# Moving the second tower pair of a recommendation kernel from before the products to a later gap

## The chip, the cores and the metric

One core of a Trainium2 chip runs the kernel. The metric is device time in microseconds (us). One profiled execution gives the trace.

## The reference

For 1024 rows, 13 dense features and 7 sparse ones go through small two-layer towers to 32 values each. The 256 values are multiplied with each other in all pairs, and the 65,536 products go through a layer of 512 and a last layer of 1.

```python
dense_out = relu(dense_features @ dw1 + db1) @ dw2 + db2
gathered  = emb_tables[arange(7)[None, :], idx]          # idx: place of each id in the tokenizers
h = relu(einsum('bfe,feh->bfh', gathered, sw1) + sb1)
sparse_out = einsum('bfh,fho->bfo', h, sw2) + sb2
concat = concatenate([dense_out, sparse_out.reshape(B, -1)], axis=1)   # 1024 x 256
flattened = einsum('bi,bj->bij', concat, concat).reshape(B, -1)        # 1024 x 65536
logits = relu(flattened @ pw1 + pb1) @ pw2 + pb2
return sigmoid(logits).squeeze()
```

## The kernel before

The eight towers are worked as four pairs (pair 0 is dense and the first sparse feature), each in two halves of 512 rows; GpSimd gathers the embedding rows in the order of the features. The products with pw1 run in 129 steps of 256 product rows: VectorE sums the weights of (i, j) and (j, i), spreads and multiplies features, ScalarE rounds weights and products to a head, VectorE makes the tails, and TensorE adds three terms into all eight PSUM banks. Before the change the towers of pairs 0 and 1 come ahead of step 0. After step 3 four banks are parked in SBUF, and the towers of pairs 2 and 3 use these banks; then step 4 begins. Steps 0 to 3 need features of pair 0 only, which are put in place without memory; every later round of steps reads its features back from DRAM into `staged`, round 1 (steps 4 to 7) those of pair 1. The sync engine's queue issues weights and staging in program order: the weights of step 4, then the staging of round 1, which waits for the store of pair 1's features, then the weights of steps 5 to 7.

Of the kernel before, what the change touches and what calls it, by code (L numbers as in the profile page):

```python
# [35 lines left out]
def rec_kernel(nc, dense, sparse, tokens, emb, dw1, db1, dw2, db2, sw1, sb1, sw2, sb2, pw1, pb1, pw2, pb2, out):  # L36
# [7 lines left out]
    NH = B // HALF  # L44
    NT = N_HID // P
    PAIRS = (F + 1) // 2
# [15 lines left out]
    STEPS = sum(n for _, _, n in ROUNDS)  # L62
    SQUARES, LAST = STEPS - 2, STEPS - 1
    PARK_AFTER = BLOCK_STEPS
    N_EARLY = 2
    W_RING = 4
    CHUNK = 1000
    N_CHUNKS = CARD // CHUNK
# [4 lines left out]
    with ExitStack() as ctx:  # L73
# [192 lines left out]

        def tower_bank(p, h):

            return 2 * p + h

        block = ctx.enter_context(nc.Block())

# [92 lines left out]
        def _(act):  # L365
# [29 lines left out]
            def tower_hidden(pieces):  # L395
                for p, h in pieces:
                    act.wait_ge(transposed, NH * p + h + 1)
                    nc.scalar.copy(tower_in_t[:, p, cols(h)], psum[:, tower_bank(p, h), :]).then_inc(in_t_ready[h], 1)  # L398
                for p, h in pieces:
                    act.wait_ge(layer1_done, NH * p + h + 1)  # L400
                    nc.scalar.activation(hidden[:, p, cols(h)], psum[:, tower_bank(p, h), :], ACT.Relu,  # L401
                                         bias=bias1[:, p:p + 1]).then_inc(hidden_ready[h], 1)
# [8 lines left out]
            def store_features(p):  # L411
                for h in range(NH):
                    act.wait_ge(feat_ready[h], p + 1)
                act.dma_start(feat_rows(64 * p, [[1, 64]]), feat[block_lanes(p), p // 2, :]
                              ).then_inc(feat_stored[p], 16)
# [16 lines left out]
                act.wait_ge(prod_ready, step + 1)  # L432
                nc.scalar.copy(x_head[:, parity, 0:tiles, :], prod[:, parity, 0:tiles, :]).then_inc(x_head_ready, 1)  # L433

            second = [(1, h) for h in range(NH)]
            tower_hidden(second)
            split_heads(0, 0, 0, w_summed, 1, reused=False)
            tower_features(second)
            store_features(1)
            for step in range(1, PARK_AFTER + 1):  # L440
                split_heads(step, step % 2, step % W_RING, w_summed, step + 1, reused=step >= 2)

            for n in range(4):
                act.wait_ge(bank_closed, n + 1)
                nc.scalar.copy(parked[:, n, :], psum[:, 4 + n, :]).then_inc(bank_parked, 1)
            tower_pieces(range(N_EARLY, PAIRS), range(NH))
            for p in range(N_EARLY, PAIRS):
                store_features(p)
            for step in range(PARK_AFTER + 1, 2 * W_RING):
                split_heads(step, step % 2, step % W_RING, w_summed, step + 1)  # L450
            with act.Fori(2, SQUARES // W_RING) as it:
                for slot in range(W_RING):
# [258 lines left out]
        @block.tensor  # L711
        def _(pe):

            pe.wait_ge(tok_checked, 1)
            pe.matmul(psum[0:1, 0, 0:1], tok_bad_any[:], ones[0:TOK_P, :], start=True, stop=True
                      ).then_inc(bad_summed, 1)
            pe.wait_ge(pool_consts, 5)
            pe.wait_ge(bad_ready, 1)
            pe.wait_ge(dense_placed, 1)
            pe.wait_ge(w1_loaded, 3 * 16)  # L720
            pe.wait_ge(w2_loaded, (F + 1) * 16)
            pe.wait_ge(w2_lane_ready, 2)

            def towers(pairs):

                pieces = [(p, h) for p in pairs for h in range(NH)]
                for p, h in pieces:
                    if h == 0:
                        pe.wait_ge(gathered[p], (1 if p == 0 else 2) * BT * 16)
                    if p >= N_EARLY:  # L730
                        pe.wait_ge(bank_parked, tower_bank(p, h) - 3)
                    for t in range(BT // NH):
                        slots = tower_in[:, h * BT // NH + t, 2 * p:2 * p + 2, :].rearrange("p s e -> p (s e)")
                        ins = pe.transpose(psum[:, tower_bank(p, h), t * P:(t + 1) * P], slots, ident[:])  # L734
                    ins.then_inc(transposed, 1)
                for p, h in pieces:
                    pe.wait_ge(in_t_ready[h], p + 1)
                    pe.matmul(psum[:, tower_bank(p, h), :], w1[:, p, :], tower_in_t[:, p, cols(h)],  # L738
                              start=True, stop=True).then_inc(layer1_done, 1)
                for p, h in pieces:  # L740
                    pe.wait_ge(hidden_ready[h], p + 1)
                    if p == 0:
                        for n in range(2):
                            pe.matmul(psum[:, SEED_BANK + 2 * h + n, :], w2_lane[:, n, :], hidden[:, 0, cols(h)],
                                      start=True, stop=True).then_inc(seed_done, 1)
                for p, h in pieces:
                    pe.matmul(psum[0:2 * S_OUT, tower_bank(p, h), :], w2[:, p, :], hidden[:, p, cols(h)],  # L747
                              start=True, stop=True).then_inc(layer2_done, 1)

            TERMS = ((w_head, x_head), (w_tail, x_head), (w_head, x_tail))  # L750

            def product(bank, term, parity, u, start=False, stop=False):

                nt, h = bank // NH, bank % NH
                w, x = TERMS[term]
                return pe.matmul(psum[:, bank, :], w[:, parity, u, nt * P:(nt + 1) * P], x[:, parity, u, cols(h)],  # L756
                                 start=start, stop=stop)

            def step_products(step, parity, fresh=()):

                pe.wait_ge(w_head_ready, step + 1)
                pe.wait_ge(x_head_ready, step + 1)
                for u in range(2):
                    for bank in range(8):
                        product(bank, 0, parity, u, start=bank in fresh and u == 0)
                pe.wait_ge(w_tail_ready, step + 1)
                for u in range(2):
                    for bank in range(8):
                        product(bank, 1, parity, u)
                pe.wait_ge(x_tail_ready, step + 1)  # L770
                for u in range(2):
                    for bank in range(8):
                        ins = product(bank, 2, parity, u)
                ins.then_inc(steps_done, 1)

            for p in range(N_EARLY):
                towers([p])
            for h in range(NH):
                pe.wait_ge(feat_ready[h], N_EARLY)
            pe.wait_ge(seeded, 2 * NH)  # L780
            step_products(0, 0, fresh=range(8))
            for step in range(1, PARK_AFTER - 1):
                step_products(step, step % 2)

            step, parity = PARK_AFTER - 1, (PARK_AFTER - 1) % 2
            pe.wait_ge(w_tail_ready, step + 1)
            pe.wait_ge(x_tail_ready, step + 1)
            for bank in END_ORDER:
                for term in range(3):
                    for u in range(2):  # L790
                        ins = product(bank, term, parity, u, stop=bank >= 4 and term == 2 and u == 1)
                if bank >= 4:
                    ins.then_inc(bank_closed, 1)
            ins.then_inc(steps_done, 1)
            towers(range(N_EARLY, PAIRS))
            for h in range(NH):
                pe.wait_ge(feat_ready[h], PAIRS)
            step_products(PARK_AFTER, PARK_AFTER % 2, fresh=range(4, 8))
            step_products(PARK_AFTER + 1, (PARK_AFTER + 1) % 2)
            with pe.Fori(PARK_AFTER // 2 + 1, SQUARES // 2) as it:  # L800
                for parity in range(2):
                    step_products(it * 2 + parity, parity)
            step_products(SQUARES - 1, (SQUARES - 1) % 2)

            pe.wait_ge(w_tail_ready, SQUARES + 1)
            pe.wait_ge(x_tail_ready, SQUARES + 1)
            for bank in END_ORDER:
                for term in range(3):
                    product(bank, term, SQUARES % 2, 0)
            pe.wait_ge(w_tail_ready, LAST + 1)  # L810
            pe.wait_ge(x_tail_ready, LAST + 1)
            for bank in END_ORDER:
                for parity, u in ((SQUARES % 2, 1), (LAST % 2, 0)):
                    for term in range(3):
                        ins = product(bank, term, parity, u, stop=parity == LAST % 2 and term == 2)
                ins.then_inc(bank_done, 1)

            for h in range(NH):
                pe.wait_ge(score_step, 2 * NT - NH + h + 1)
                pe.matmul(psum[0:1, 4 + h, :], ones[:], score[:, h, :], start=True, stop=True).then_inc(logits_done, 1)  # L820
# [22 lines left out]
```

## Time and profile before

| What | Value |
|---|---|
| time, median of 3 runs | 1483.06 us (1476.51 to 1484.22) |
| profiled execution: time of its span | 1473.6 us |
| PE busy | 1429.7 us (97%), in tenths 2, 7, 8, then 9 in all slices |
| VectorE busy | 1221.6 us (83%) |
| ScalarE busy | 395.3 us (27%) |
| GpSimd busy | 75.2 us (5%), all in the first three of 40 slices |
| DMA moved | mean 105 GB/s; 141 GB/s in the busiest slice |
| chain that ended last | PE 93%, POOL 5%, issue 2% |
| store of one pair's features, issue to landing | 3.1 us |

A slice is a fortieth of the span, 36.8 us. The chain is followed back from the last instruction, at each step to what released it. PE is TensorE, DVE VectorE, ACT ScalarE, POOL GpSimd, SP the sync engine.

### The profile page before, as it was taken

To read this page: it belongs to the slowest core of one execution; us is meant where nothing else is said; L and a number is where in the kernel's file an instruction comes from. 1 tells how busy PE (TensorE), PEld (TensorE's weight loads), DVE (VectorE), ACT (ScalarE), POOL (GpSimd) and SP (SyncE) were. 2 spreads that over 40 slices of the span, in tenths; PEclk is the share of its full clock that TensorE was granted. 3 is DMA by queue.
4 is the path that set the end of the run, shared out by engine and by line. 5 is a ranking of instruction groups with operands and counts; after the bars stand their busy time and mean duration, and the time that the engine had idled before them with its cause. 6 is when DMAs were issued, how large, how long until landed. Compare 5 with 4: busy or idle time off the path is not lost.

```text
span 1473.6 us, 16091 instructions
## 1 busy us (share of the span) xinstructions
PE 1429.7 (97%) x6246; PEld 1170.6 (79%) x6246; DVE 1221.6 (83%) x1068; ACT 395.3 (27%) x297; POOL 75.2 (5%) x67
## 2 busy tenths in 40 slices
PE   2789999999999999999999999999999999999999
PEld 1567888888888888888888888888888888888887
DVE  1867898888898888888888887988889888889894
ACT  1333223223222232222322222223222232222223
POOL 6860000000000000000000000000000000000000
PEclk9999999999999999999999999999999999999999
DMA  4424332422424333233332233322333323324320
GB/s 141 134 84 129 127 130 85 135 93 87 140 85 130 98 114 103 96 101 99 114 111 89 92 107 114 106 93 87 117 110 101 98 85 116 110 95 135 123 77 1
DMA packets 66337, 154.39 MB, mean 105 GB/s; under 512 B 11793, under 2 KB 11793, under 8 KB 66322
## 3 DMA queue, kind: packets, MB, share of 16 engines
q1 hardware_dynamic: 63070, 151.34, 32.5%
q0 software_dynamic: 1792, 1.84, 0.6%
q10 hardware_dynamic: 1460, 1.05, 0.3%
q8 instruction: 4, 0.07, 0.0%
q14 instruction: 11, 0.09, 0.0%
HBM read 153.14 MB, written 1.05 MB: 105 GB/s over the span
## 4 chain that ended last, share of the span: by engine, by line
PE 93%; POOL 5%; issue 2%; ACT 0%; DMA 0%; DVE 0%; POOLq 0%; DVEq 0%
PE psum L756 92%; POOL tower_in L359 5%; PE psum L738 0%; PE psum L747 0%; DMA tower_in<-in_L_rec_emb_tables,row 0%; POOLq L73 0%; ACT result L476 0%; PE psum L734 0%; PE psum L820 0%; POOL rank_i L341 0%; DVEq L508 0%; DVE tower_in_t L706 0%; ACT hidden L469 0%; ACT hidden L401 0%; POOL w L339 0%
## 5 line engine op out<-in xcount | busy, mean ns | idle before, releaser
L756 PE MATMUL psum<-x_head,w_head 128*128 128x512 f32 x2056 | 491.9, 389 | 2.9 <-ACT feat L407 2.1
L756 PE MATMUL psum<-x_head,w_tail 128*128 128x512 f32 x2056 | 491.7, 389 | 0.0
L756 PE MATMUL psum<-x_tail,w_head 128*128 128x512 f32 x2056 | 491.7, 389 | 0.0
L756 PEld LDWEIGHTS psum<-x_head,w_head 128*128 128x128 f32 x2056 | 385.7, 188 | 84.6 <-ACT feat L407 4.6
L756 PEld LDWEIGHTS psum<-x_head,w_tail 128*128 128x128 f32 x2056 | 385.9, 188 | 80.2
L756 PEld LDWEIGHTS psum<-x_tail,w_head 128*128 128x128 f32 x2056 | 385.9, 188 | 80.2
L431 ACT CAST w_head<-w_ij 128x1024 fp32r<-128x1024 f32 x129 | 135.0, 1047 | 990.5 <-PE psum L756 933.1
L606 DVE STREAM_SHUFFLE prod<-cur 128x1024 f32<-128x1024 f32 x254 | 332.0, 1359 | 0.0
L619 DVE TENSOR_TENSOR w_tail<-w_ij,w_head 128x1024 fp32r<-128x1024 f32 x129 | 157.7, 1222 | 192.5 <-ACT w_head L431 192.5
L624 DVE TENSOR_TENSOR x_tail<-prod,x_head 128x2048 fp32r<-128x2048 f32 x129 | 294.1, 2280 | 8.7 <-ACT x_head L433 8.7
L612 DVE TENSOR_TENSOR prod<-prod,cur 128x2048 f32<-128x2048 f32 x127 | 291.7, 2297 | 0.4
L433 ACT CAST x_head<-prod 128x2048 fp32r<-128x2048 f32 x129 | 245.4, 1902 | 20.2 <-DVE prod L612 20.1
L600 DVE TENSOR_TENSOR w_ij<-w_ij,w_ji 128x1024 f32<-128x1024 f32 x127 | 156.1, 1229 | 1.8 <-DVE cur L592 1.3
L359 POOL DMA_INDIRECT tower_in<-in_L_rec_emb_tables,row x56 | 72.5, 1295 | 24.1 <-issue 16.8
L734 PE MATMUL psum<-ident,tower_in 128*128 128x128 f32 x32 | 6.0, 351 | 31.6 <-DMA tower_in<-in_L_rec_emb_tables,row 31.6
L734 PEld LDWEIGHTS psum<-ident,tower_in 128*128 128x128 f32 x32 | 4.9, 182 | 33.0 <-issue 21.6
L592 DVE COPY cur<-staged 128x2048 f32<-128x2048 f32 x16 | 19.6, 1227 | 6.1 <-DVE x_tail L624 6.0
L398 ACT COPY tower_in_t<-psum 128x512 f32<-128x512 f32 x7 | 3.9, 587 | 41.7 <-PE psum L734 41.7
L577 DVE COPY tower_in_t<-psum 128x512 f32<-128x512 f32 x1 | 0.7, 691 | 16.8 <-PE psum L734 16.8
L738 PE MATMUL psum<-tower_in_t,w 128*128 128x512 f32 x16 | 12.6, 944 | 0.0
L747 PE MATMUL psum<-hidden,w 128*64 128x512 f32 x16 | 7.5, 598 | 1.7 <-ACT hidden L401 1.7
L738 PEld LDWEIGHTS psum<-tower_in_t,w 128*128 128x128 f32 x16 | 4.3, 292 | 5.1 <-issue 3.6
(49 smaller groups left out, 57.2 us busy)
## 6 DMA issues: line engine op xcount, KB each, us to landing
w_ij<-in_L_rec_pw SPq DMA_DIRECT2D x257, 256.0 KB
w_ji<-in_L_rec_pw SPq DMA_DIRECT2D x127, 512.0 KB
staged<-features_dram SPq DMA_DIRECT2D x16, 512.0 KB
staged<-features_dram SPq DMA_DIRECT2D x64, 128.0 KB
features_dram<-feat ACTq DMA_DIRECT2D x4, 256.0 KB, 3.1
tower_in<-in_L_rec_emb_tables,row POOLq DMA_INDIRECT x56, 3.4
w_ji<-in_L_rec_pw SPq DMA_DIRECT2D x1, 256.0 KB
w<-in_L_rec_sw SPq DMA_DIRECT2D x7, 8.0 KB, 2.4
```

What stands on the lines that cost most here:

```text
L359: pool.indirect_dma_start(out=tower_in[:, t, f + 1, :], out_offset=None, in_=emb_rows, in_offset=bass.IndirectOffsetOnAxis(ap=row[:, t, f: ...
L431: nc.scalar.copy(w_head[:, parity, 0:tiles, :], w_ij[:, slot, 0:tiles, :]).then_inc(w_head_ready, 1)
L433: nc.scalar.copy(x_head[:, parity, 0:tiles, :], prod[:, parity, 0:tiles, :]).then_inc(x_head_ready, 1)
L592: v.tensor_copy(cur[:].rearrange("p a n -> p (a n)"), staged[:].rearrange("p a n -> p (a n)")).then_inc(staged_free, 1)
L600: v.tensor_tensor(w_ij[:, slot].rearrange(flat), w_ij[:, slot].rearrange(flat), w_ji[:, slot].rearrange(flat), ALU.add).then_inc(w_summed, 1)
L606: ins = v.stream_shuffle(prod[:, parity, u, :], cur[:, 1, :], spread_mask(kind, t + u))
L612: v.tensor_tensor(prod[:, parity], prod[:, parity], cur[:, 0:1, :].to_broadcast([P, 2, B]), ALU.mult).then_inc(prod_ready, 1)
L619: v.tensor_tensor(w_tail[:, parity, 0:tiles, :], w_ij[:, slot, 0:tiles, :], w_head[:, parity, 0:tiles, :].bitcast(F32), ALU.subtract).then ...
L624: v.tensor_tensor(x_tail[:, parity, 0:tiles, :], prod[:, parity, 0:tiles, :], x_head[:, parity, 0:tiles, :].bitcast(F32), ALU.subtract).th ...
L734: ins = pe.transpose(psum[:, tower_bank(p, h), t * P:(t + 1) * P], slots, ident[:])
L738: pe.matmul(psum[:, tower_bank(p, h), :], w1[:, p, :], tower_in_t[:, p, cols(h)], start=True, stop=True).then_inc(layer1_done, 1)
L756: return pe.matmul(psum[:, bank, :], w[:, parity, u, nt * P:(nt + 1) * P], x[:, parity, u, cols(h)], start=start, stop=stop)
```

## The change

One pair instead of two stands ahead of the products. The towers of pairs 1 and 2 run together in the gap after step 3, in the four parked banks, and pair 3 follows in the banks of pair 1. On ScalarE the rounding of step 4's heads now comes after these towers, and pair 1's features are stored in the gap.

```diff
--- before.py
+++ after.py
@@ -62,7 +62,7 @@
     STEPS = sum(n for _, _, n in ROUNDS)
     SQUARES, LAST = STEPS - 2, STEPS - 1
     PARK_AFTER = BLOCK_STEPS
-    N_EARLY = 2
+    N_EARLY = 1
     W_RING = 4
     CHUNK = 1000
     N_CHUNKS = CARD // CHUNK
@@ -266,7 +266,7 @@
 
         def tower_bank(p, h):
 
-            return 2 * p + h
+            return 2 * p + h if p == 0 else 4 + 2 * ((p - 1) % 2) + h
 
         block = ctx.enter_context(nc.Block())
 
@@ -432,21 +432,23 @@
                 act.wait_ge(prod_ready, step + 1)
                 nc.scalar.copy(x_head[:, parity, 0:tiles, :], prod[:, parity, 0:tiles, :]).then_inc(x_head_ready, 1)
 
-            second = [(1, h) for h in range(NH)]
-            tower_hidden(second)
             split_heads(0, 0, 0, w_summed, 1, reused=False)
-            tower_features(second)
-            store_features(1)
-            for step in range(1, PARK_AFTER + 1):
+            for step in range(1, PARK_AFTER):
                 split_heads(step, step % 2, step % W_RING, w_summed, step + 1, reused=step >= 2)
 
             for n in range(4):
                 act.wait_ge(bank_closed, n + 1)
                 nc.scalar.copy(parked[:, n, :], psum[:, 4 + n, :]).then_inc(bank_parked, 1)
-            tower_pieces(range(N_EARLY, PAIRS), range(NH))
-            for p in range(N_EARLY, PAIRS):
-                store_features(p)
-            for step in range(PARK_AFTER + 1, 2 * W_RING):
+            second, third, fourth = ([(p, h) for h in range(NH)] for p in range(N_EARLY, PAIRS))
+            tower_hidden(second)
+            tower_hidden(third)
+            tower_features(second)
+            store_features(1)
+            tower_features(third)
+            store_features(2)
+            tower_pieces([3], range(NH))
+            store_features(3)
+            for step in range(PARK_AFTER, 2 * W_RING):
                 split_heads(step, step % 2, step % W_RING, w_summed, step + 1)
             with act.Fori(2, SQUARES // W_RING) as it:
                 for slot in range(W_RING):
@@ -727,8 +729,10 @@
                 for p, h in pieces:
                     if h == 0:
                         pe.wait_ge(gathered[p], (1 if p == 0 else 2) * BT * 16)
-                    if p >= N_EARLY:
+                    if 0 < p < 3:
                         pe.wait_ge(bank_parked, tower_bank(p, h) - 3)
+                    elif p == 3:
+                        pe.wait_ge(feat_ready[h], 2)
                     for t in range(BT // NH):
                         slots = tower_in[:, h * BT // NH + t, 2 * p:2 * p + 2, :].rearrange("p s e -> p (s e)")
                         ins = pe.transpose(psum[:, tower_bank(p, h), t * P:(t + 1) * P], slots, ident[:])
@@ -792,7 +796,8 @@
                 if bank >= 4:
                     ins.then_inc(bank_closed, 1)
             ins.then_inc(steps_done, 1)
-            towers(range(N_EARLY, PAIRS))
+            towers((1, 2))
+            towers((3,))
             for h in range(NH):
                 pe.wait_ge(feat_ready[h], PAIRS)
             step_products(PARK_AFTER, PARK_AFTER % 2, fresh=range(4, 8))
```

## Rows read from the trace of the kernel before

**Rows 1.** Timeline, TensorE: start us, us, engine, line, operation [idle before <-releaser].
```profile
53.73 3.91 PE L756 MATMUL psum<-x_head,w_head 128*128 128x512 f32 x16 [2.06 <-ACT feat L407]
...
97.37 1.03 PE L734 MATMUL psum<-ident,tower_in 128*128 128x128 f32 x8
...
101.84 1.09 PE L734 MATMUL psum<-ident,tower_in 128*128 128x128 f32 x8 [3.44 <-DMA tower_in<-in_L_rec_emb_tables,row]
...
113.37 3.89 PE L756 MATMUL psum<-x_head,w_head 128*128 128x512 f32 x16 [0.82 <-issue]
```

**Rows 2.** Timeline, all engines: step 0's products, then round 1's staging, copy, rounding.
```profile
41.26 2.29 DVE L612 TENSOR_TENSOR prod<-prod,cur 128x2048 f32<-128x2048 f32 x1
...
58.71 0.54 SPq L233 DMA_DIRECT2D staged<-features_dram  x1
...
81.53 1.23 DVE L592 COPY cur<-staged 128x2048 f32<-128x2048 f32 x1 [0.29 <-DVE x_tail L624]
...
88.98 1.92 ACT L433 CAST x_head<-prod 128x2048 fp32r<-128x2048 f32 x1 [1.24 <-DVE prod L612]
```

## The prediction

> Through most of the span TensorE bounds the kernel: it is busy in nearly every slice, so a delay before step 4 is never made up, and the end moves by as much as the start of step 4 moves. Before, step 4 started at 113.37 us, behind the last gather, whose transposes could start only at 101.84 [rows 1].
>
> The change takes pair 1's tower from in front of step 0. Step 0 then waits for its products, done at 43.55 us, and their rounding, 1.9 us, so it starts near 45.5 instead of 53.73, 8 us earlier [rows 1, 2]. Steps 0 to 3 took 43.6 us, 53.73 to 97.37, so they end near 89 [rows 1]. This gain is not kept as such: pair 3 still waits for the gather, though its tower, now alone, should end 2 to 4 us sooner.
>
> What decides is a new chain. Step 4 multiplies features staged from pair 1, and those are now made only in the gap. A two-pair tower took 11.5 us from 101.84 to 113.37 [rows 1], so pair 1's features come near 100. From features to the issue of staging took 5.0 us, 53.73 to 58.71 [rows 1, 2], giving 105. Staging moves 1 MB; at the page's best 141 GB/s that is an estimated 7.4 us, giving 112.5. Copy, weight sum, shuffles, multiply and rounding took 81.53 to 90.90, 9.4 us [rows 2], so step 4 starts near 122, about 8.5 us later than before. The queue that waits for the store also holds back the weights of steps 5 to 7, and TensorE idles some 10 us, which may cost its clock a little.
>
> If instead the staging lands within 3 or 4 us of the store and the gather, with VectorE idle beside it, ends earlier, step 4 starts near 114 and the time is about 1483 us, no slower.
>
> I predict 1492 us, 1480 to 1501; faster by over 0.5%: 0.06, within 0.5%: 0.33, slower by over 0.5%: 0.61.

## The result and the profile after

The change makes the kernel slower by about half a per cent.

| | Before | After |
|---|---|---|
| median time, 14 runs each | 1476.46 us | 1484.03 us |
| lowest to highest | 1471.16 to 1484.22 us | 1483.21 to 1485.16 us |
| ratio, 95% interval | | 1.0047 (1.0030 to 1.0063) |
| profiled span | 1473.6 us | 1483.4 us |

Two things are to be seen at once. The medians lie 7.57 us apart. And the kernel before spreads over 13 us, the changed one over 2; of the three runs of before that were known ahead (median 1483.06) two came from its upper end.

First the page of the changed kernel: span, the granted clock in 40 slices, and two groups of part 5 (busy us, mean ns, then idle time before them and what ended it).

```profile
span 1483.4 us, 16092 instructions
...
PEclk9898999999999999999999999999999999999999
...
L760 PE MATMUL psum<-x_head,w_head 128*128 128x512 f32 x2056 | 497.3, 393 | 19.6 <-ACT x_head L433 19.6
...
L594 DVE COPY cur<-staged 128x2048 f32<-128x2048 f32 x16 | 19.6, 1226 | 41.9 <-DMA staged<-features_dram 36.0
```

VectorE's copy of a staged round waited 36.0 us for the staging DMA, and TensorE's first products waited 19.6 us for ScalarE's rounding; in the kernel before the two groups had 6.1 and 2.9 us of idle time. Next TensorE's timeline of the changed kernel (start us, us, instructions, idle time before and its releaser).

```profile
44.95 6.70 PE L760 MATMUL psum<-x_head,w_head 128*128 128x512 f32 x16 [8.72 <-ACT x_head L433]
...
91.44 1.91 PE L738 MATMUL psum<-ident,tower_in 128*128 128x128 f32 x16
...
102.72 1.09 PE L738 MATMUL psum<-ident,tower_in 128*128 128x128 f32 x8
...
107.78 1.90 PE L751 MATMUL psum<-hidden,w 128*64 128x512 f32 x4 [0.87 <-ACT hidden L401]
120.52 6.48 PE L760 MATMUL psum<-x_head,w_head 128*128 128x512 f32 x16 [10.83 <-ACT x_head L433]
```

These answer to [rows 1]. Step 0 starts at 44.95 us instead of 53.73, and steps 0 to 3 end at 91.44 instead of 97.37, so of 8.8 us gained 5.9 are left: the first 16 products took 6.70 us where they took 3.91 before. Pair 3's transposes at 102.72 no longer wait for a gather. Step 4, though, starts at 120.52, 7.15 us later than before, after 10.83 us of idle time, and its first 16 products again are long, 6.48 us against 3.89. The two together, 7.15 + 2.59 = 9.74 us, are the difference of the two spans, 9.8 us.

The chain of waits of the changed kernel between 100 and 121 us (start us, us, what) names what step 4 waited for.

```profile
101.11 0.69 ACT feat L407
...
101.87 2.92 DMA features_dram<-feat
...
104.81 0.54 SPq L233
...
107.02 4.07 DMA staged<-features_dram
...
111.11 1.24 DVE cur L594
...
118.47 1.91 ACT x_head L433
...
120.52 29.62 PE psum L760 x118
```

Pair 1's features are ready at 101.80, their store lands at 104.79, staging lands at 111.09, and copy, weight sum, shuffles, multiply and rounding take up to 120.4: 18.7 us from features to products. The copy at 111.11 and the rounding at 118.47 answer to 81.53 and 88.98 of [rows 2]: the same work, some 30 us later. No later step stands still: the idle times of 8.72 and 10.83 us make up the whole 19.6 us that the page shows ahead of these products, so the weights of steps 5 to 7, which the same queue issues behind the staging, held nothing up. The delay of step 4 reaches the end as it is.

Stretches of the changed kernel: PE, PEld, DVE, ACT and POOL busy us (instructions), then granted clock, DMA share, GB/s.

```profile
38.00:50.00 12.00, 5.05 (x12) 4.02 (x13) 11.97 (x14) 3.89 (x3) 10.17 (x7) 0.61 0.41 112
44.95:51.65 6.70, 6.70 (x17) 5.30 (x18) 6.70 (x7) 0.81 (x1) 5.79 (x4) 0.55 0.54 171
104.81:111.11 6.30, 3.88 (x8) 1.14 (x8) 0.00 (x0) 3.29 (x6) 0.00 (x0) 1.00 0.96 261
120.50:127.00 6.50, 6.48 (x17) 5.18 (x18) 6.50 (x7) 0.82 (x1) 0.00 (x0) 0.57 0.75 232
```

The granted clock is 0.55 of full speed through the first 16 products of step 0 and 0.57 through those of step 4, so at both starts most of the time passed at the lower level of 1.2 GHz; from 104.81 to 111.11 us, while staging runs and VectorE stands still, it is 1.00. The Trainium skill, "TensorE: Matmul & The Clock Gate", section "What's actually happening", says that the throttled clock is the default and that activity releases it; the trace agrees, with 8.72 and 10.83 us of idle time ahead of the two long groups.

### The profile page after: what moved, and what is told of

The parts are those of the page before. It is cut to its first block, busy times and chain, and to the rows that moved or that the text cites. A ratio compares the mean times of both kernels' runs of the same rounds, so it can differ in the third digit from the quotient of the medians.

```text
span 1483.4 us, 16092 instructions
## 1 busy us (share of the span) xinstructions
PE 1430.8 (96%) x6246; PEld 1173.3 (79%) x6246; DVE 1221.3 (82%) x1068; ACT 395.5 (27%) x297; POOL 70.2 (5%) x67
## 4 chain that ended last, share of the span: by engine, by line
PE 96%; DVE 1%; DMA 1%; issue 1%; POOL 1%; ACT 1%; SPq 0%; DVEq 0%; POOLq 0%; ACTq 0%
PE psum L760 95%; PE psum L742 0%; POOL tower_in L359 0%; DMA tower_in<-in_L_rec_emb_tables,row 0%; DVE prod L608 0%; DVE prod L614 0%; DMA staged<-features_dram 0%; ACT x_head L433 0%; PE psum L751 0%; PE psum L738 0%; PE psum L748 0%; DMA features_dram<-feat 0%; SPq L243 0%; ACT hidden L401 0%; DVE w_ij L602 0%
## 5 line engine op out<-in xcount | busy, mean ns | idle before, releaser
L760 PE MATMUL psum<-x_head,w_head 128*128 128x512 f32 x2056 | 497.3, 393 | 19.6 <-ACT x_head L433 19.6
L760 PEld LDWEIGHTS psum<-x_head,w_head 128*128 128x128 f32 x2056 | 389.9, 190 | 102.4 <-issue 21.3
L359 POOL DMA_INDIRECT tower_in<-in_L_rec_emb_tables,row x56 | 67.5, 1205 | 23.5 <-issue 16.8
L594 DVE COPY cur<-staged 128x2048 f32<-128x2048 f32 x16 | 19.6, 1226 | 41.9 <-DMA staged<-features_dram 36.0
L742 PE MATMUL psum<-tower_in_t,w 128*128 128x512 f32 x16 | 9.3, 712 | 2.4 <-ACT tower_in_t L398 2.4
```

The lines of the kernel that those rows point to most:

```text
L359: pool.indirect_dma_start(out=tower_in[:, t, f + 1, :], out_offset=None, in_=emb_rows, in_offset=bass.IndirectOffsetOnAxis(ap=row[:, t, f: ...
L594: v.tensor_copy(cur[:].rearrange("p a n -> p (a n)"), staged[:].rearrange("p a n -> p (a n)")).then_inc(staged_free, 1)
```

## Experiments

Six kernels were run. In five of them the features of some pair are replaced by another's, so that a wait goes away while all work stays; the one with matmuls in the idle time computes the same. Edits are shown against the changed kernel, those of the fourth kernel against the kernel before.

### Round 1 staged from pair 0

```diff
-            start = k * 64 if how == BLOCK else 0
+            start = (0 if k == 1 else k * 64) if how == BLOCK else 0
...
-                        sp.wait_ge(feat_stored[z], 16)
+                        sp.wait_ge(feat_stored[0 if z == 1 else z], 16)
+                        if z == 2:
+                            sp.wait_ge(feat_stored[1], 16)
```

> Changes the computation: the features staged for round 1 are those of pair 0, stored early, in place of pair 1's, so steps 4 to 7 multiply other values; amounts, sizes and order of all work stay. Theory: step 4 waits for the chain of pair 1's tower, store, staging and products (120.52 us in the profile after, with the first 16 products at 6.48 instead of 3.8 us). Without the chain step 4 waits only for pair 3's features (110.4 us) and for ScalarE's rounding behind them, 2.9 us, so it starts at 113 to 114 us, and the time falls by 7 to 10 us, to 1474 to 1477. Rival: the longer gap on TensorE (two tower phases one after the other) and ScalarE's order set the start; then the time stays within 3 us of 1484.

Measured: median 1477.39 us over 10 runs; seven lie at 1476.9 to 1478.9, three at 1484.4 to 1485.9. The kernel before on the same chip: 1479.25 us (29 runs, 1472.31 to 1485.12); ratio 0.9995 (0.9971 to 1.0019). The seven lie at the upper end of the 1474 to 1477 us expected without the chain, or up to 2 us above it. The profiled execution is one of the long ones (span 1482.7 us), and its TensorE timeline shows a different wait.

```profile
108.15 1.97 PE L740 MATMUL psum<-ident,tower_in 128*128 128x128 f32 x8 [5.71 <-DMA tower_in<-in_L_rec_emb_tables,row]
...
120.86 5.51 PE L762 MATMUL psum<-x_head,w_head 128*128 128x512 f32 x16 [4.36 <-ACT x_head L435]
```

Pair 3's transposes waited 5.71 us for the gather, and step 4 started no sooner than in the changed kernel (120.86 against 120.52 us), though the chain is gone. Three gathers between 48 and 74 us had taken 6.45 to 7.62 us each, and the last one ended at 106.57. This run alone does not separate the chain from the gathers; the fifth kernel does.

### The same, with step 4 rounded ahead of the towers

```diff
-            for step in range(1, PARK_AFTER):
+            for step in range(1, PARK_AFTER + 1):
                 split_heads(step, step % 2, step % W_RING, w_summed, step + 1, reused=step >= 2)
...
-            for step in range(PARK_AFTER, 2 * W_RING):
+            for step in range(PARK_AFTER + 1, 2 * W_RING):
```

> As the run with pair 0's features staged for round 1, and ScalarE also rounds step 4's heads ahead of the towers, as it did before the change. Theory: step 4 then starts as soon as pair 3's features are out, near 110.5 us, and the time is 2 to 4 us below that of the other run, 1471 to 1474. Rival: without the idle time of VectorE the gathers of pair 3 end later, as in the profile before (101.84 us), and hold the tower; then this run is no faster than the other, or varies from run to run by some us as the kernel before does.

Measured: median 1476.52 us over 10 runs, four at 1471.8 to 1473.0, three at 1476.3 to 1477.6, three at 1483.3 to 1483.5; ratio 0.9969 (0.9946 to 0.9991) against the same runs of before. Both expectations came true, in different executions. In the profiled one (span 1481.6 us) TensorE waited 10.01 us for the gather:

```profile
112.17 1.97 PE L740 MATMUL psum<-ident,tower_in 128*128 128x128 f32 x8 [10.01 <-DMA tower_in<-in_L_rec_emb_tables,row]
...
121.34 3.92 PE L762 MATMUL psum<-x_head,w_head 128*128 128x512 f32 x16 [0.82 <-issue]
```

### Matmuls in the idle time

```diff
+            def keep_busy(n, bank, p):
+                for _ in range(n):
+                    pe.matmul(psum[:, bank, :], w1[:, p, :], tower_in_t[:, p, cols(0)], start=True, stop=True)
...
             for p in range(N_EARLY):
                 towers([p])
+            keep_busy(8, 2, 0)
...
             towers((3,))
+            for h in range(NH):
+                pe.wait_ge(feat_ready[h], 3)
+            keep_busy(10, 6, 1)
```

> The changed kernel, with matmuls into free banks, whose results nobody uses, while TensorE would idle: 8 ahead of step 0 and 10 ahead of step 4, some 0.9 us each. Theory: the first 16 products of step 0 (6.70 us) and of step 4 (6.48 us) are slow because the clock fell in the idle time before them; kept busy, both take 3.8 to 4.0 us, step 4 starts 2.8 us earlier, and the time falls by 5 to 6 us, to 1478 to 1479. Rival: they are slow for another reason (staging and weights arriving at the same time); then the time stays at 1483 to 1485.

Measured: median 1481.93 us over 12 runs, ratio 1.0018 (0.9998 to 1.0037) to the kernel before on the same chip; 2.1 us below the changed kernel's 1484.03, where 5 to 6 were expected. Its TensorE timeline:

```profile
37.66 7.13 PE L756 MATMUL psum<-tower_in_t,w 128*128 128x512 f32 x16
46.51 3.88 PE L764 MATMUL psum<-x_head,w_head 128*128 128x512 f32 x16 [1.72 <-ACT x_head L433]
...
108.30 8.85 PE L756 MATMUL psum<-tower_in_t,w 128*128 128x512 f32 x20
120.16 5.50 PE L764 MATMUL psum<-x_head,w_head 128*128 128x512 f32 x16 [3.01 <-ACT x_head L433]
```

Step 0's first products took 3.88 us instead of 6.70, with the granted clock at 1.00 from 38 to 50 us. Ahead of step 4 the matmuls ended 3.01 us too soon, and its first 16 products still took 5.50 us. From step 0 to step 4 it is 73.65 us here and 75.57 us in the changed kernel, but step 0 itself started 1.56 us later, behind pair 0's features, so step 4 came only 0.36 us sooner. So the idle time does cost clock; ahead of step 4 its cost only fell from 2.6 to 1.6 us, and the full 5 to 6 us were not shown. The profiled execution (1483.75 us) is one of the longer ones.

### The kernel before without the wait for the last gathers

```diff
-                        pe.wait_ge(gathered[p], (1 if p == 0 else 2) * BT * 16)
+                        pe.wait_ge(gathered[min(p, 2)], (1 if p == 0 else 2) * BT * 16)
...
-                        slots = tower_in[:, h * BT // NH + t, 2 * p:2 * p + 2, :].rearrange("p s e -> p (s e)")
+                        q = min(p, 2)
+                        slots = tower_in[:, h * BT // NH + t, 2 * q:2 * q + 2, :].rearrange("p s e -> p (s e)")
```

> The kernel before, with the tower of pair 3 reading the embedding rows of pair 2 again (so its features are others) and not waiting for the last gathers, which still run. Theory: the spread of the kernel before (1471.2 to 1484.2 us over 14 runs; the changed kernel 1483.2 to 1485.2) comes from the end of the gathers, for which TensorE waited 3.44 us in the profiled run; without that wait every run lies at 1470 to 1473. Rival: the spread comes from elsewhere; then this kernel's runs spread over some 10 us as well.

Measured: median 1470.32 us, six runs from 1469.99 to 1471.70; ratio 0.9927 (0.9903 to 0.9952). The spread of 13 us is gone, and TensorE goes from step 3 to step 4 without a wait for rows:

```profile
99.09 1.91 PE L735 MATMUL psum<-ident,tower_in 128*128 128x128 f32 x16
...
109.74 3.91 PE L757 MATMUL psum<-x_head,w_head 128*128 128x512 f32 x16 [0.82 <-issue]
```

From the end of step 3 to step 4 it is 10.65 us here and was 16.00 in the profile before: the wait of 3.44 us, and slower matmuls behind it, with the granted clock at 0.72 from 101.8 to 108 us there and at 1.00 through this gap here. So the kernel before was held by the end of the gathers, by an amount that differs from run to run: its medians of 1476.46, 1479.25 and 1479.77 us in three sets of runs lie 6.1 to 9.5 us above this one.

### The changed kernel without chain and without gather wait

The edits of the first and of the last kernel together.

> As the run that stages pair 0's features for round 1 (no chain through pair 1's store), and the tower of pair 3 reads pair 2's embedding rows again and does not wait for the last gathers, so the features of pair 3 are others too. Theory: the chain alone made the change slow, and the runs near 1485 us of the kernel with the chain removed were held by the gathers; so now all runs lie at 1475 to 1478 us, and in the trace step 4 starts near 113.5 us, held by ScalarE's rounding behind pair 3's features. Rival: the later gap itself is longer than before; then runs near 1484 us remain and step 4 starts near 120 us.

Measured: median 1477.26 us, ten runs from 1476.49 to 1478.72; ratio 0.9991 (0.9970 to 1.0011) to 1479.77 us, the kernel before on the same chip. The group of runs near 1485 is gone, which were the gathers.

```profile
102.37 1.09 PE L741 MATMUL psum<-ident,tower_in 128*128 128x128 f32 x8
...
113.69 5.48 PE L763 MATMUL psum<-x_head,w_head 128*128 128x512 f32 x16 [4.36 <-ACT x_head L435]
```

Step 4 starts at 113.69 us, 6.83 us sooner than in the changed kernel, and its first products are 1.00 us shorter; the profiled spans lie 7.9 us apart (1483.4 and 1475.5), the medians 1484.03 - 1477.26 = 6.77 us, from two sets of runs. Since the changed kernel does not wait for rows, that is the chain: some 7 to 8 us. What it waits for now, 4.36 us, is ScalarE's rounding behind the towers, and this idle time too is followed by long products, 5.48 us.

### The same, with step 4 rounded ahead of the towers

The edit of the second kernel on top.

> As the kernel without chain and without the wait for the last gathers, with step 4's rounding ahead of the towers as before the change. Theory: step 4 starts behind pair 3's features, near 110.5 us, and all runs lie at 1471 to 1474 us, 3 to 5 us below the same kernel with the late rounding, which is the price of ScalarE's new order. Against the kernel before without the gather wait (1470.3 us, step 4 at 109.74 us) it would show that the change brings nothing even with its chain taken away, since the 8 us of the earlier step 0 are spent on the third tower pair, the second phase and the slow first products of step 0. Rival: the early step 0 is kept; then it lies at 1463 to 1466 us.

Measured: median 1472.04 us, seven runs from 1471.63 to 1472.58; ratio 0.9943 (0.9923 to 0.9963).

```profile
45.17 6.66 PE L763 MATMUL psum<-x_head,w_head 128*128 128x512 f32 x16 [8.73 <-ACT x_head L435]
...
110.64 3.89 PE L763 MATMUL psum<-x_head,w_head 128*128 128x512 f32 x16 [0.82 <-issue]
```

Step 4 starts at 110.64 us, and its first products take 3.89 us. ScalarE's late rounding was thus worth 5.2 us once the chain is gone (the traces show 3.05 at the start and 1.59 in the products); in the changed kernel itself it hides behind the chain, as its rounding at 118.47 waits for VectorE's products. Even this kernel is 1.7 us above the kernel before without gather wait, which ran in another set, and 0.9 us by the two profiled spans (1470.9 and 1470.0): the earlier step 0 brought nothing.

## Why the prediction was right or wrong

**The main cause was named rightly.** Steps 4 to 7 multiply features of pair 1 that have been stored to memory and staged back, and with pair 1's tower in the later gap this way begins only at 101.8 us. Step 4 started at 120.52 us in the profile after, against 113.37 before. With these steps' staging taken from pair 0's features, and pair 3's tower not waiting for its rows, the kernel took 1477.26 us and step 4 started at 113.69: so the chain through store and staging holds 6.8 us of the changed kernel's 1484.03, and 7.9 us between the two profiled spans.

**Its size came out well, by errors that cancel.** The forecast for step 4 was 122 us. Step 0 was to start at 45.5 and did at 44.95. Steps 0 to 3 were to take 43.6 us and took 46.5, because the first 16 products, behind 8.72 us of idle time, ran 2.8 us longer at a granted clock of 0.55; the forecast looked for a cost of the clock only ahead of step 4, and called it little, where the products took 2.6 us longer. In return, the tower took 10.4 us (91.44 to 101.80) and not 11.5, features to staging 3.0 us and not 5.0, because the store of pair 1's features, 5.0 us from issue to landing in the profile before (3.1 is the median of its four stores), took 2.9, and staging 6.3 us (104.81 to 111.11) and not 7.4: the page's best slice, 141 GB/s, is a mean over 36.8 us, and in these 6.3 us the queues moved 261 GB/s. From copy to products it was 9.4 us, as said.

**The step that failed is the base of the sum, and with it that the delay comes on top of the wait for rows.** The predicted 1492 us was 1483.06, the median of three runs, plus some 9, and pair 3 was still to wait for the gather. But the added time had been worked out against the profiled execution, whose span was 1473.6 us, and in it TensorE waited 3.44 us for the last gathers. The runs of before do not agree with each other: 14 of them lie from 1471.16 to 1484.22 us, with a median of 1476.46; only two reach 1483, and that both were among the three known ahead is chance. With that wait taken out of the kernel before, six runs lie from 1469.99 to 1471.70. So a run at 1483 already holds, by that difference, some 13 us of waiting for rows and of what follows from it. The changed kernel does not add its chain on top of that: the chain takes the place of this wait. Its last gather instruction ends at 94.6 us (100.2 in the profiled execution before), and its pair 3 does not wait. ScalarE's timeline of the changed kernel (start us, us) shows pair 3's last features and step 4's rounding:

```profile
109.72 0.68 ACT L407 ACTIVATE feat<-psum,bias 64x512 f32<-64x512 f32 x1 [0.18 <-PE psum L751]
...
118.47 1.90 ACT L433 CAST x_head<-prod 128x2048 fp32r<-128x2048 f32 x1 [3.64 <-DVE prod L614]
```

These features are ready at 110.40 us and the rounding, which waits for the products behind the staging, starts at 118.47, so by an estimate from these two rows the gathers could end some 8 us later and the time would stay; all runs lie within 2 us. Added to the profiled span, the same 8.5 us give 1482.1 us, and the span was 1483.4.

**The chances.** Slower by over 0.5% was held likeliest, at 0.61; the ratio is 1.0047, with an interval of 1.0030 to 1.0063, so it is slower beyond the noise, and the bound of 0.5% lies inside the interval; the two medians alone give 1.0051. These runs do not tell which side of the bound the change is on. Against the kernel before without its gather wait the change costs 13.7 us (1484.03 - 1470.32); the 6 us that the median run of before spent on gathers are what makes it 7.6.

**The way to the other side was half right.** It held that staging may land soon and that the gather, with VectorE idle, ends earlier. VectorE did stand still for 36.0 us and the gathers did end 5.6 us earlier, as GpSimd's timeline of the changed kernel shows (start us, us of one gather):

```profile
73.30 2.58 POOL L359 DMA_INDIRECT tower_in<-in_L_rec_emb_tables,row  x1 [0.30 <-issue]
76.18 0.94 POOL L359 DMA_INDIRECT tower_in<-in_L_rec_emb_tables,row  x1 [0.30 <-issue]
...
93.66 0.94 POOL L359 DMA_INDIRECT tower_in<-in_L_rec_emb_tables,row  x1 [0.30 <-issue]
```

From 76.18 us, when VectorE has stopped (its last instruction ends at 75.06), each gather takes 0.94 us. It gained nothing, since step 4 waited for staging and not for rows. Idle time of VectorE does not make the gathers early by itself: with steps 4 to 7 staged from pair 0's features, VectorE stood still for 34.5 us too, but three earlier gathers had taken 6.45 to 7.62 us each, against 3.07 at most in the changed kernel, and the last ended at 106.6. There pair 3 waited for rows, and three of ten runs came out at 1484.4 to 1485.9 us.

**What the changed order brings without these waits.** With the chain through store and staging, ScalarE's later rounding of step 4's heads and pair 3's wait for gathered rows all taken out, the changed order took 1472.04 us, and the order before without its wait for rows 1470.32. By the traces of these two, step 0 starts 10.30 us earlier (45.17 against 55.47), but steps 0 to 3 take 2.78 us longer, with long first products behind 8.73 us of idle time, and the gap up to step 4 takes 8.42 us longer (19.07 against 10.65), with one more tower pair and a second tower phase: 0.90 us are lost. Unused matmuls in the idle time ahead of step 0 brought its first products down to 3.88 us in another kernel; the two together were not run.

## What to carry to other kernels

When work is moved later, follow its results to their first consumer, through stores and reloads and whatever queue waits for them; here the way of 18.7 us from pair 1's features through store, staging, copy and rounding to step 4's products set the start of step 4, and not the tower. When runs of a kernel spread by more than the change is worth, find in the trace the wait that makes the spread, and put the sum on the execution whose rows it uses. A new wait that runs beside an old one replaces it and is not added to it. Idle time that opens ahead of TensorE's work costs more than its length: here, behind idle times of 3.01 to 10.83 us, 1.5 to 2.8 us more each time, in the first 16 products.

## What the runs showed of the hardware that was not expected

- **Gathers beside VectorE.** A gather instruction takes 0.94 us on GpSimd while VectorE is idle, and up to 7.6 us while it works. The timeline of the kernel with round 1 staged from pair 0, all engines:

```profile
48.44 2.34 DVE L628 TENSOR_TENSOR x_tail<-prod,x_head 128x2048 fp32r<-128x2048 f32 x1
48.49 7.58 POOL L361 DMA_INDIRECT tower_in<-in_L_rec_emb_tables,row  x1 [0.30 <-issue]
...
50.63 2.35 DVE L616 TENSOR_TENSOR prod<-prod,cur 128x2048 f32<-128x2048 f32 x1
...
52.84 1.28 DVE L604 TENSOR_TENSOR w_ij<-w_ij,w_ji 128x1024 f32<-128x1024 f32 x1
...
53.97 1.28 DVE L623 TENSOR_TENSOR w_tail<-w_ij,w_head 128x1024 fp32r<-128x1024 f32 x1
...
55.11 1.43 DVE L610 STREAM_SHUFFLE prod<-cur 128x1024 f32<-128x1024 f32 x1
...
56.38 0.94 POOL L361 DMA_INDIRECT tower_in<-in_L_rec_emb_tables,row  x1 [0.30 <-issue]
```

  The gather at 48.49 lasts until 56.07, through four two-input instructions of VectorE (x tails, products, weight sum, weight tails), and ends in its shuffles. The Trainium skill, "SBUF — State Buffer", section "SBUF: two separate sides", tells of a port pair that VectorE and GpSimd share as an exclusive lock, taken among others by VectorE's instructions with two inputs in SBUF against a GpSimd instruction that reads SBUF. This gather agrees with that. But in the changed kernel gathers of 1.9 us came through beside the same instructions, so the rule alone does not say when one is held for 7.6 us. All four kernels with round 1 staged from pair 0 show two gathers of 7.6 us in their profiled execution, and no other kernel shows one above 5.3; why stays open.
- **Idle time and clock.** Idle times of 3.01, 4.36, 8.72 and 10.83 us were followed by first groups of 16 products of 5.50, 5.48, 6.70 and 6.48 us; after 0.82, 1.72 and 2.06 us the same group took 3.88 to 3.92 us. The length of the idle time alone does not set the loss: ahead of step 0 nearly the same idle time, 8.72 to 8.76 us, was followed by 5.43 us in two kernels, 6.21 in one, 6.66 and 6.70 in two.
